# Edge convolution with a segment maximum: byte tile numbers, windowed trees, a new order of VectorE's work, and self edges by a unit matrix

## The edit

Winners' tile numbers are stored and loaded as bytes for ScalarE's tiles; ScalarE's loads land in two byte buffers of their own, and there are three one-hot buffers in place of four. Distances and trees look at a window of the sorted places, by tile, instead of all 48; sources outside it join the losers. Self edges are marked ahead of the sort, and a first pass of 4 rounds multiplies `near` with the unit matrix. The losers' list of the second part is cut from 416 to 392 steps. The early trees come sooner, the flags' sum later, the simulated costs differ, and result groups are joined between the last steps. The diff, cut:

```diff
-PARTS = ((0, 12, 112), (12, 49, 416))
+PARTS = ((0, 12, 112), (12, 49, 392))
-OHS = 4
+OHS = 3
-CUTS = ((36, 416), (44, 480), (49, 528))
-FINALS_FROM, FINALS_EVERY = 448, 8
+CUTS = ((36, 400), (44, 472), (49, 504))
+FINALS_FROM, FINALS_EVERY = 432, 8
+LANDING, MARGIN, MOST_STEPS = 4.6, 1.5, 4
-EARLY_TREES = 4
+EARLY_TREES = 6
+TREES_FROM = 2
+def window(g):
+    per_tile, before, upto = 32.0 / 49, g // 2 * 4, min(g // 2 * 4 + 3, 48)
+    low, high = per_tile * before, per_tile * upto
+    first = max(0, math.floor(low - 2.75 * math.sqrt(low)))
+    count = max(8, -(-(math.ceil(high + 2.75 * math.sqrt(high) + 2) - first) // 4) * 4)
+    first = min(first, KM - count)
+    return first, first + count
...
 def schedule():
-            if landed[n] > now:
+                if b >= FLYING:
+                    issue = max(issue, landed[(b - FLYING) * GATHERS])
+                issue += GATHERS * gather
+                landed += [issue + LANDING] * GATHERS
+                issue += 1.25 * finals.get((b + 1) * GATHERS, 0)
+            if landed[n] + MARGIN > now:
                 break
...
             def load(t):
-                if t >= OHS:
+                if by_dve(t):
                     sp.wait_ge(oh_used, t - OHS + 1)
+                elif act_count(t) >= 2:
+                    sp.wait_ge(oh_abs, act_count(t) - 1)
...
+                    sp.dma_start(coming[q], winner_bytes[t:t + 1, :].to_broadcast([P, tiles * P])).then_inc(bytes_in[q], 16)
...
             def one_hot(t):
-                nc.scalar.activation(oh[t % OHS], oh[t % OHS], ACT.Abs, bias=neg_l[:, 0:1]).then_inc(oh_abs, 1)
+                if t >= OHS:
+                    act.wait_ge(oh_used, t - OHS + 1)
+                act.wait_ge(bytes_in[k % 2], 16 * (k // 2 + 1))
+                nc.scalar.activation(oh[t % OHS], coming[k % 2], ACT.Abs, bias=neg_l[:, 0:1]).then_inc(oh_abs, 1)
...
+            for n in range(rounds):
+                a, z = UNITS[n]
+                if n == 2:
+                    pe.wait_ge(flags_ready, 1)
+                    nc.tensor.matmul(flag_ps, ones[:, :], flags[:, :], start=True, stop=True).then_inc(flags_made, 1)
+                if n >= 2:
+                    pe.wait_ge(max_done, n - 1)
+                for t in range(a * GROUP, min(z * GROUP, tiles)):
+                    at = (t % GROUP) * P
+                    for part in range(3):
+                        last = nc.tensor.matmul(bank(4 * (n % 2) + t // GROUP - a)[:, at:at + P], near[:, t, part, :],
+                                                unit[:, :], start=part == 0, stop=part == 2)
+                last.then_inc(dense_made, 1)
...
             def lists(h):
+                then(V.tensor_tensor(S1[:, :, a:z], S0[:, :, a:z], nid[:, None, a:z].to_broadcast([P, KS, z - a]), ALU.is_equal))
+                settled()
+                then(V.scalar_tensor_tensor(S0[:, :, a:z], S1[:, :, a:z], float(IS_SELF), S0[:, :, a:z], ALU.mult, ALU.add))
                 settled()
...
             def loser_flags(h):
-                then(V.tensor_tensor(eq[:, 1:KM, :], J[:, 1:KM, :], J[:, 0:KM - 1, :], ALU.is_equal))
+                then(V.tensor_tensor(eq[:, 1:u, :], J[:, 1:u, :], J[:, 0:u - 1, :], ALU.is_equal))
+                then(V.tensor_tensor(eq[:, u:KM, :], J[:, u - 1:KM - 1, :], under[:, u:KM, None].to_broadcast([P, KM - u, n]),
+                                     ALU.max))
...
+                then(V.tensor_tensor(eq[:, u:KM, :], J[:, u:KM, :], eq[:, u:KM, :], ALU.is_le))
+                then(V.scalar_tensor_tensor(far, J[:, 0:o, :], float(tiles), far, ALU.is_lt, ALU.mult))
+                then(V.tensor_tensor(eq[:, 0:o, :], eq[:, 0:o, :], far, ALU.max))
...
             def tree(g):
-                then(V.tensor_tensor(mine[:, 0:n, 0:24, :], mine[:, 0:n, 0:24, :], mine[:, 0:n, 24:48, :], ALU.min))
+                then(V.tensor_tensor(mine[:, 0:n, 0:half, :], mine[:, 0:n, 0:half, :], mine[:, 0:n, half:2 * half, :], ALU.min))
...
             for n in rest_steps:
                 chain_step(n)
+                for g in joins_behind(n):
+                    join(g)
```

More of the change, by code:

```diff
@@ L68, in schedule, with last_halvings @@
+def last_halvings(g):
+    first, end = window(g)
+    n, left = (end - first) // 4, []
+    while n > 2:
+        n -= n // 2
+        left.append(n)
+    return left
+def tree_pieces(g):
+    first, end = window(g)
+    half = (end - first) // 2 * 100
+    costs = [0.17 + half * 0.00052, 0.17 + half * 0.00026]
+    if g % 2 or g == 24:
+        costs += [0.17 + n * 200 * 0.00052 for n in last_halvings(g)] + [0.4]
+    return [("tree", c) for c in costs]
 def schedule():
-    pieces = [("lists", 7.4)] + [("check", 2.0)] * 3
@@ L74, in schedule @@
-    for i in range(21):
-        pieces += [("sort", 1.6)]
-    pieces += [("tiles", 2.4)] + [("flags", 1.9)] * FLAG_PIECES + [("words", 3.9)] * WORD_PIECES
+    pieces = [("lists", 12.0, 2.2), ("check", 1.1, 1.5), ("check", 1.9, 1.5), ("check", 1.9, 1.5)]
+    pieces += [("sort", 1.52, 1.5)] * 21 + [("tiles", 2.3, 1.7)]
+    pieces += [("flags", cost, 1.8) for cost in (2.2, 2.8, 2.7, 2.7, 4.2, 0.1)]
+    pieces += [("words", cost, 1.8) for cost in (5.4, 4.5, 5.7, 2.2, 3.2)]
     trees = 0
     for i in range(stages(1)):
-        pieces += [("move", 3.8), ("move", 2.7)]
-        if i >= stages(1) - EARLY_TREES:
-            pieces += tree_pieces(trees)
+        long = i < stages(1) - 3
+        pieces += [("move", 3.05 if long else 1.4, 1.5), ("move", 2.95 if long else 0.9, 1.5)]
+        if TREES_FROM <= i < TREES_FROM + EARLY_TREES:
+            pieces += [(name, cost, 1.6) for name, cost in tree_pieces(trees)]
@@ L82, in schedule @@
             trees += 1
[L83 to L86, removed]
+    pieces += [("list", 2.2, 1.4), ("verdict", 0.2, 1.3)]
+    pieces += [("round", 2.2, 1.3)] + [("round", 1.75, 1.3), ("disorder", 0.8, 1.3)] + [("round", 1.75, 1.3)] * 2
     for t in range(49):
-        pieces += [("round", 1.85)] * 4
+        for r in range(4):
+            pieces += [("round", (2.15, 1.65, 1.65, 1.65)[r] + 1.8 * (r == 0 and t % 4 == 2), 1.3)]
@@ L89, in schedule @@
         if trees < 25:
-            pieces += tree_pieces(trees)
+            pieces += [(name, cost, 1.4) for name, cost in tree_pieces(trees)]
             trees += 1
     first, total = PARTS[0][2], PARTS[0][2] + PARTS[1][2]
-    now, issue, n, landed, steps = 0.0, 0.0, 0, [], []
-    done, listed = [], None
-    for k, (name, cost) in enumerate(pieces):
+    finals = {FINALS_FROM + g * FINALS_EVERY: GROUP for g in range(CUTS[0][0] // GROUP)}
+    now, issue, n, landed, done, listed, steps = 0.0, 0.0, 0, [], [], None, []
@@ L96, in schedule @@
+    for name, cost, gather in pieces:
         now += cost
-        here = []
         if name == "list":
             listed = now
-        while n < total and len(here) < 4:
-            if n % GATHERS == 0 and len(landed) <= n:
+        here = []
+        while n < total and len(here) < MOST_STEPS:
+            if len(landed) <= n:
                 b = n // GATHERS
@@ L116, in schedule @@
         steps.append(here)
-    return [name for name, _ in pieces], steps, list(range(n, total)), first, total
+    return [name for name, _, _ in pieces], steps, list(range(n, total)), first, total
 def edgeconv(nc, x, src, dst, W, b, out):
@@ L168, in edgeconv @@
         base = sb("base", [P, tiles, D], F32)
-        ohs = sb("ohs", [P, (OHS - 1) * tiles * P // 2], F32)
+        ohs = sb("ohs", [P, OHS * tiles * P // 2], F32)
         hT = sb("hT", [P, tiles * P], F32)
@@ L179, in edgeconv @@
         iot16 = sb("iot16", [P, KS * 37 + LEFT], I16)
+        nid = sb("nid", [P, tiles], I16)
+        under = sb("under", [P, KM], I16)
+        over = sb("over", [P, KM], I16)
         last_j = sb("last_j", [P, 1], F32)
@@ L191, in edgeconv @@
         ident = sb("ident", [P, P], F32)
-        minus = sb("minus", [P, P], BF16)
+        unit = sb("unit", [P, P], BF16)
         zero_i = sb("zero_i", [1, KS], I32)
@@ L318, in edgeconv @@
         k2_ready = sem("k2_ready")
-        oh_in = [sem(f"oh_in{q}") for q in range(OHS)]
+        bytes_in = [sem(f"bytes_in{q}") for q in range(2)]
+        oh_in = [sem(f"oh_in{q}") for q in range(2)]
         oh_abs = sem("oh_abs")
@@ L346, in act_count, with joins_behind @@
             return sum(not by_dve(i) for i in range(t))
+        opens = [window(g)[0] for g in range(0, 25, 2)]
+        closes = [window(g)[1] for g in range(0, 25, 2)]
+        assert opens == sorted(opens) and closes == sorted(closes) and opens[0] == 0 and closes[-1] == KM
         def stores_until(i):
             return i // 2 + 1
+        decide_at = min(all_steps, -(-(all_steps - len(rest_steps)) // GATHERS) * GATHERS + GATHERS)
+        finals_at = {FINALS_FROM + g * FINALS_EVERY: g for g in range(early_groups)}
+        def joins_behind(n):
+            k = (n - rest_steps[0]) // GATHERS
+            if n % GATHERS != GATHERS - 1 or n - rest_steps[0] < GATHERS or n >= all_steps - GATHERS:
```

(85 more changed lines are left out.)

124 lines of the change are left out of this document (81 added, 43 removed).

## What the kernel has to compute

```python
# x (6250, 128); src, dst (206250,): 100000 random edges in both directions and a self edge of every node, sorted by dst
h = jnp.maximum(_layernorm(x, axis=-1), 0.0)
x_i, x_j = h[dst], h[src]
msg = jnp.concatenate([x_i, x_j - x_i], axis=-1) @ W.T + b
out = jax.ops.segment_max(msg, dst, num_segments=6250)
return x + jnp.where(jnp.isfinite(out), out, 0.0)
```

## Where the time went without the edit

| what | value |
|---|---|
| median of 3 runs | 1060.43 us |
| the profiled execution's own time | 1069.43 us |
| its span | 1067.8 us |
| busy: VectorE, GpSimd, TensorE, ScalarE | 849.3, 679.7, 596.0, 579.2 us |
| VectorE busy between 200 and 300 us | 90.5 of 100 us |
| VectorE busy between 500 and 600 us | 91.9 of 100 us |
| VectorE busy between 820 and 980 us, rounds alone | 62.2 of 160 us |
| mean granted TensorE clock, share of full | 0.80 |

### One profiled run, no edit

The page is one execution under the profiler, slowest core; times in us unless marked ns, Lnnn a source line. Parts: engine busy times, 40 slices in busy tenths (PEclk is TensorE's granted clock), DMA queues, the critical chain, the costliest instruction groups (busy, mean ns, idle before and its releaser), DMA issues.

```text
span 1067.8 us, 7969 instructions
## 1 busy us (share of the span) xinstructions
PE 596.0 (56%) x2393; PEld 276.8 (26%) x2393; DVE 849.3 (80%) x1318; ACT 579.2 (54%) x255; POOL 679.7 (64%) x638
## 2 busy tenths in 40 slices
PE   3454892000026666567677777678676644742765
PEld 2343462000012222222232232333222211211223
DVE  7899899999828899798989897878676734833758
ACT  4644313000599969789697748667566470660400
POOL 1677888777476766576767766765456656656421
PEclk9887796555567888888888899989888878877886
DMA  8731232333736666666666677666556545634525
GB/s 253 185 75 23 60 83 64 84 86 85 203 118 196 212 204 188 174 184 202 200 203 200 175 243 219 204 208 218 169 197 202 187 118 140 200 122 126 122 45 172
DMA packets 118582, 169.54 MB, mean 159 GB/s; under 512 B 19974, under 2 KB 100340, under 8 KB 111995
## 3 DMA queue, kind: packets, MB, share of 16 engines
q1 hardware_dynamic: 98210, 127.54, 37.4%
q0 software_dynamic: 20144, 40.52, 16.0%
q10 hardware_dynamic: 184, 0.96, 0.3%
HBM read 127.34 MB, written 42.45 MB: 159 GB/s over the span
## 4 chain that ended last, share of the span: by engine, by line
DVE 47%; PE 18%; issue 16%; another core or an unknown queue 11%; ACT 4%; DMA 3%; POOL 1%; DVEq 0%; SPq 0%; POOLq 0%
PE ps L772 18%; DVE acc L1188 13%; DVE maxima L1131 9%; DVE hT L1138 3%; DVE acc L1093 2%; DVE pos L863 2%; DVE sorts_mem L959 2%; DMA ohs<-winners 1%; DVE ohs L1176 1%; DVE sorts_mem L958 1%; DVE hT L1151 1%; DVE acc L1084 1%; ACT ohs L534 1%; ACT ohs L536 1%
## 5 line engine op out<-in xcount | busy, mean ns | idle before, releaser
L655 POOL DMA_INDIRECT rows<-near_table,idx x527 | 575.8, 1093 | 294.4 <-issue 141.4
L772 PE MATMUL ps<-ohs,near 128*128 128x481 bf16 x1443 | 360.3, 409 | 192.2 <-DVE acc L1188 118.4
L1188 DVE TENSOR_TENSOR acc<-ps,acc 128x1924 f32<-128x1924 f32 x192 | 338.3, 1780 | 157.2 <-remote 114.2
L534 ACT ACTIVATE ohs<-ohs,neg_l 128x6272 bf16<-128x6272 bf16 x25 | 138.0, 5520 | 218.7 <-DMA ohs<-winners 195.4
L772 PEld LDWEIGHTS ps<-ohs,near 128*128 128x128 bf16 x1443 | 146.7, 107 | 405.7 <-issue 150.2
L1131 DVE SCALAR_TENSOR_TENSOR maxima<-maxima,fresh,rows 128x128 f32<-128x128 f32 x527 | 185.3, 352 | 18.7 <-DMA rows<-near_table,idx 2.5
L772 PE MATMUL ps<-sorts_mem,near 128*128 128x481 bf16 x468 | 121.2, 419 | 74.7 <-remote 38.4
L527 ACT ACTIVATE hT<-k,off 128x2400 bf16<-128x2400 int16 x49 | 108.9, 2281 | 92.5 <-DVE hT L1143 92.5
L536 ACT ACTIVATE ohs<-ohs 128x6272 bf16<-128x6272 bf16 x25 | 135.8, 5431 | 0.8
L772 PEld LDWEIGHTS ps<-sorts_mem,near 128*128 128x128 bf16 x468 | 48.4, 109 | 147.1 <-issue 72.2
L627 POOL DMA_INDIRECT ohs<-src_pad,start_i x49 | 52.6, 1074 | 34.9 <-DVE start_i L876 20.6
(11 more groups left out here) (169 smaller groups left out, 524.2 us busy)
## 6 DMA issues: line engine op xcount, KB each, us to landing
ohs<-winners SPq DMA_DIRECT2D x37, 1568.0 KB
running_max<-maxima SPq DMA_DIRECT2D x66, 512.0 KB
sorts_mem<-winners SPq DMA_DIRECT2D x12, 1568.0 KB
rows<-near_table,idx POOLq DMA_INDIRECT x527
acc<-in_x SPq DMA_DIRECT2D x6, 512.0 KB, 5.6
near_table<-acc SPq DMA_DIRECT2D x12, 256.0 KB
base<-in_x SPq DMA_DIRECT2D x1, 2744.0 KB
out_x<-hT SPq DMA_DIRECT2D x12, 224.0 KB
```

The costliest lines, as they stand in the source:

```text
L534: nc.scalar.activation(oh[t % OHS], oh[t % OHS], ACT.Abs, bias=neg_l[:, 0:1]).then_inc(oh_abs, 1)
L655: nc.gpsimd.indirect_dma_start(rows[:, n % (SLOTS * GATHERS), :], None, near_table[:, :], bass.IndirectOffsetOnAxis(idx[:, n:n + 1], 0)).t ...
L772: last = nc.tensor.matmul(bank(4 * (n % 2) + c - UNITS[r][0])[:, 0:CHUNK], near[:, t, part, :], oh[t % OHS][:, at:at + CHUNK], start=part ...
L1188: V.tensor_tensor(into, found, into, ALU.max).then_inc(max_done, 1)
```

## Measured

Change in run time: +1.4%.

After the change the kernel takes 1076.91 us, the median of 10 runs (1068.45 to 1093.09); the kernel before took 1063.57 us beside it (10 runs, 1049.66 to 1087.77). The ratio, taken over the fast executions of both kernels alone, is 1.0141, 95% interval 1.009 to 1.0193: slower by 1.4%.

A forecast was written before the change was run, and what follows sets the result against it. The dense part, with VectorE about 90% busy, was taken to set the end. Rounds from 300 us, 7 us of unit pass, 598 us for 49 tiles and a 25 us tail gave 930 us, stated as 935, range 885 to 1000 us.

The forecast's parts named there:

- The step that failed: Dense part: VectorE's unnamed 114 us wait ahead of rounds was taken for gathers reached too early, which the new order eases.
- VectorE's need in the dense part: Dense part: rounds 7.1 us, running maximum 2.8, trees and one-hot tiles about 1.5 a tile; forecast 12.2 us a tile.
- The byte loads: ScalarE's 186 us wait for winners' broadcasts: bytes halve three of four broadcasts and let its loads run ahead of TensorE.
- The start: Before the dense part: the list at about 295 us and rounds from 300 us, mainly by putting trees earlier.
- The unit pass: First pass of the dense part: four more rounds, adding 7 us.
- 24 fewer steps: Second part's running maximum and gathers: frees VectorE by 8 us and GpSimd by about 30 us.
- The named way to no gain: Dense part: gathers or half-clock TensorE with three buffers keep tiles at 14.8 to 15 us; within 2% had chance 0.06.

## Afterwards

### Why the prediction was wrong

The main cause of the measured outcome: the change moved the first hand-offs from TensorE to VectorE onto the stretch in which GpSimd issues its first 24 gathers of the second part, and while GpSimd issues back to back, VectorE often learns late that TensorE is done. One round that TensorE had finished at 311.08 us was taken up at 336.03 us. With all gathers of the second part left out the changed kernel took 906.7 us and the old one 930.0 us, so the rest of the change gains 23 us; with the gathers they took 1076.9 and 1063.6 us. The gathers thus cost 170 us after and 134 us before, and these 37 us outweigh the gain. With only the first 24 gathers left out the changed kernel took 1058.8 us, and with all gathers kept but GpSimd at most 12 steps ahead of VectorE, not 24, it took 1057.8 us, both beside 1061.3 us for the old one: the loss is gone either way.

In what follows a late start is VectorE's start of a round behind the later of two ends, of TensorE's matmuls for it and of VectorE's own instruction before, less 0.1 us a round and never below 0.

- **The step that failed** read VectorE's unnamed wait of 114 us ahead of its rounds as gathers that its running maximum reached too early, to be cured by a better order of the work. The running maximum waited for gathers only 2.5 us in the old profile, in a row of its own. The wait stands ahead of rounds, whose input comes from TensorE, and TensorE had ended those matmuls before it. The new order didn't cure that: after 400 us such late starts add up to 110.8 us after and 108.2 us before, and 32.7 us more came at the start, where before there were none. Before, GpSimd issued its first 24 gathers from 290.91 to 322.82 us while VectorE mostly stood for trees, 13 us for one of them, and VectorE took up no round until 323.17 us.
- **VectorE's need in the dense part was right**: 11.4 to 12.2 us a tile was forecast, and without the gathers the changed kernel went from its first round with a one-hot matrix at 310.67 us to its last at 883.05 us, 572.4 / 49 = 11.7 us a tile. But the old kernel without gathers took 930.0 us, the very sum that was forecast for the changed one. The gain of about 125 us that the forecast gave to the change was thus nearly all the end of a wait that the change doesn't touch.
- **The byte loads act on a wait off the path.** ScalarE's wait for broadcasts fell from 186.5 to 50.8 us as forecast, and 195.0 us of waiting for TensorE to free a buffer took its place. In the old kernel without gathers ScalarE still stood 108.5 us for the broadcasts, while VectorE waited no more than 20.7 us for TensorE in its rounds. A filler transfer behind each byte load left the time at 1075.3 us.
- **The start was half right.** The first copy was forecast for 300 us and came at 302.34 us; the list came at 301.55 us, not 295 us; what was added ahead of it cost more, or the earlier trees gave back less, than estimated. The unit pass is 7.1 us of VectorE, as forecast, and 27.3 us of waiting beside it. With 24 fewer steps the running maximum is 8.9 us shorter; 8 us was forecast.
- **The named way to no gain**, that rounds stay bound at 14.8 to 15 us a tile and the end stays near 1060 us, is close to what came: from the first one-hot round at 337.31 us to the last round at 1041.13 us a tile takes 14.4 us. It named gathers, or a half clock with three buffers, as what might bind the rounds. Gathers it was, though not by VectorE's waiting for their rows but by the late signal of TensorE's; for want of that mechanism this and a loss together got a chance of under a tenth.

Where VectorE waits for TensorE and the gathers are left out, it starts the round a median of 0.04 us behind the end of TensorE's last matmul; with the gathers one start came 23.75 us late. The Trainium skill, "TensorE: Matmul & The Clock Gate", section "The cost: per-tile semaphore tail", measures about 26 ns for each semaphore increment behind packed small matmuls, which these kernels don't use. The 0.04 us are of that size; with the gathers the signal took far longer, and the measurement decides.

Open: by what path GpSimd's gathers hold these signals, and why 30 rounds of the kernel after began promptly amid a stream while 19 others did not. The two longest holds end some 4 us behind the last issue of a stream (332.0 and 336.03 us; 841.3 and 845.64 us), so the issuing and the queue of transfers behind it can't be told apart by these runs. The late starts grew by 35.3 us and the price of the gathers by 37 us; that these agree so well is in part luck, since the profiled executions lie 6 us above and 12 us below their medians and the kernels without gathers were run once.

### What to carry to other kernels

When an engine waits for an unnamed releaser ahead of work whose input is long finished, look at what the other engines do from the end of that work to the end of the wait, and leave that activity out once before you forecast that a new order will cure the wait. A fix for a large wait is worth nothing on an engine that another wait holds anyway: look for who needs its output at that time. Where GpSimd streams gathers beside a TensorE-to-VectorE pipeline, a hand-off that is put earlier may land in the stream; there it paid to bound how far GpSimd may run ahead (12 steps in place of 24 took the changed kernel from 1.4% slower than the old one to no slower), and plain loads from SyncE, of other rows, held nothing up.

### What was unexpected of the hardware

The counter by which TensorE tells that a round is done rose up to 23.75 us late while GpSimd issued gathers, and then VectorE, ScalarE and TensorE, where all three waited for it, went on within 0.3 us of each other. The two longest holds ended behind streams of 24 issues. There a hold feeds on itself: GpSimd stops when its 24 slots are full, and VectorE empties none while it is held. Shorter holds ended amid a stream as well. A shorter lead of 12 steps made the longest hold 8.3 us, and left the sum of the late starts at 135.0 us against 143.5 us in one execution of each; gathers of 32 bytes a row left 124.1 us; as many 64 KB loads issued by SyncE left none, and 905.5 us in all.

TensorE's granted clock falls with the holds. The windows of the kernel after, in and behind two holds (us, then TensorE's busy time and count, its clock, DMA share, GB/s):

```profile
312.00:336.00 24.00, 2.62 (x12) 0.61 0.18 47
337.00:400.00 63.00, 42.49 (x172) 0.86 0.44 134
...
826.00:846.00 20.00, 0.09 (x1) 0.58 0.26 83
846.00:866.00 20.00, 15.28 (x63) 0.91 0.35 110
```

The window of the kernel with SyncE's loads in the first of these stretches:

```profile
312.00:336.00 24.00, 17.77 (x84) 1.00 0.68 218
```

In a hold TensorE stands and the mean clock is 0.58 to 0.61 of full, near its lower level of 1.2 GHz; without the hold it is 1.00 in the same stretch, with 84 matmuls. The DMA engines are idle for the most part too, 0.18 against 0.68, so they aren't what is full in a hold.

The Trainium skill, "DMA: Bandwidth & Descriptors", in its section "SWDGE vs HWDGE vs iDMA", says that GpSimd's own cores write the descriptors of its transfers, and that dedicated hardware writes those of SyncE's and ScalarE's. No row shows who writes a descriptor. The runs show that SyncE's loads brought no hold (0 us of late starts); that descriptor writing is what delays signals, no run here shows.
